# A DLRM tower on one core: GpSimd paces its gathers by a wait on every third landing instead of memsets, and the ids' broadcast is issued in four transfers

## The chip, the core and the metric

One core of a Trainium2 chip runs the whole program. The metric is the device time of one execution in microseconds; lower is better. The engines are TensorE (PE, with its weight loads shown as PEld), VectorE (DVE), ScalarE (ACT), GpSimd (POOL) and SyncE (SP). Each follows its own instruction stream, and they meet only at semaphores. DMAs are issued here from SP, ACT and POOL.

## The reference

There are 2048 samples with 32 categorical fields each. Every field picks a row of 64 numbers from its own table (1000 to 125000 rows). The 496 dot products of pairs of these rows, and 16 dense features, go through three dense layers.

```python
e = jnp.stack([tbl_0[ids[:, 0]], ..., tbl_31[ids[:, 31]]], axis=1)
gram = jnp.einsum('bnd,bmd->bnm', e, e)
z = gram[:, rows, cols]                      # upper triangle, 496 numbers
h = jnp.concatenate([z, dense_ctx], axis=1)  # 512
h = jnp.maximum(h @ W_top1 + b_top1, 0.0)
h = jnp.maximum(h @ W_top2 + b_top2, 0.0)
y = h @ W_top3
```

## The kernel before

The batch is cut into 8 steps (`SUPERS`) of 256 samples (two tiles of 128). For each step the 32 embeddings of each sample are brought into `rows[:, parity]` (two buffers, by the parity of the step), in 32 slots that form 8 groups of 4.

Two different ways fill the slots.

- **Looked up.** 17 small tables (1000 or 1250 rows) lie in SBUF, split into three bfloat16 parts (`split_sb`). VectorE compares the ids, which were broadcast to 125 partitions (`place`), with a list of codes and writes one-hot matrices (`make_onehot`, L518, two instructions of half a table each). TensorE multiplies them with the parts (`look_up`, L308), and VectorE adds the three parts (`add_parts`, L526). This fills slots 0 to 16.
- **Gathered.** The 15 large tables stay in HBM. GpSimd issues an indirect DMA for each table and each tile (`gather`, L258), so 30 for a step and 240 in all. They fill slots 17 to 31, in that order, and raise the semaphore `rows_landed` of their parity and group when they land.

For the ids, the looked-up columns are written once as float16 into a scratch tensor in HBM. For each step SP then issues one DMA that repeats the step's 17 x 256 ids on 125 partitions (L235 for step 1, L231 in `refill_place` for the later ones; ACT issues step 0's in two pieces, L470). `refill_place(s)` waits until the one-hots of step s-2 are made and stands behind the `pairs` moves on SP, so that it is issued in the transposes of step s-2. VectorE waits for it ahead of the first one-hot of a step (L514), near the end of that same step s-2.

TensorE is always one step ahead with the look-ups. A step s on TensorE has three stretches: first 8 groups of transposes (L294) with one look-up of step s+1 ahead of each but the first; then gram batches (L323) with ten more look-ups; then the dense layers of step s-1 (L335, L345, L352). TensorE waits for `rows_landed` ahead of a group's transposes (L283). The last step has no look-ups; its last group of transposes, then its gram batches and the layers, are the tail of the program. Steps 1 to 6 run in a loop of three passes on every engine but GpSimd, whose stream is written out.

GpSimd's stream is the gathers of all steps in order. A gather of step s waits for `turned_drained` of step s-2 where a group begins. Behind each gather stands a memset of 384 columns of a tensor that nobody reads (`pause`, L265). Each memset waits for the memset before it. On POOL the next gather comes behind the memset. At its end GpSimd issues six of the last `pairs` moves (L197).

SP also carries the weights at the start, and for each step the sixteen moves from `folded` to `pairs` (L197) and four small dense loads (L224), behind `refill_place`.

Of the kernel before, what the change touches and what calls it, by code (L numbers as in the profile page):

```python
# [10 lines left out]
P = 128  # L11
TILES = 2
SUPER = TILES * P
# [10 lines left out]
GROUP_F = 4  # L24
GROUPS = FIELDS // GROUP_F
# [9 lines left out]
UNITS = len(LOOKED_UP)  # L35
# [3 lines left out]
TP = 125  # L39
# [8 lines left out]
RING = 4  # L48

FIRST_PIECES = [(0, 4), (4, UNITS)]  # L50
PIECE_OF = [p for p, (a, b) in enumerate(FIRST_PIECES) for _ in range(a, b)]

TURN_UNITS = [[]] + [[u] for u in range(GROUPS - 1)]
# [3 lines left out]
READY_MADE = 3  # L57
assert READY_MADE < RING and READY_MADE <= UNITS and not any(GRAM_UNITS[SLOTS - READY_MADE + 1:])
SP_MOVES = 10
PAUSE = 384  # L60
MOVES = [(i, jq) for i in range(QUAD) for jq in range(QUAD)]
LAYER1_BEFORE, LAYER2_BEFORE, LAYER3_BEFORE = (4, 5), 6, 7

# [31 lines left out]
def build(nc, ids, tables, dense, w1, b1, w2, b2, w3, identity, second, looked_ids, codes, out):  # L95
    fp32, i32, bf16, fp16 = mybir.dt.float32, mybir.dt.int32, mybir.dt.bfloat16, mybir.dt.float16
# [4 lines left out]
    with ctx:  # L101
        def sb(name, shape, dt):
            return ctx.enter_context(nc.sbuf_tensor(name, shape, dt))
# [4 lines left out]
        def sem(name):  # L108
            return ctx.enter_context(nc.semaphore(name))
# [6 lines left out]
        h1 = sb("h1", [P, OT1, SUPER], fp32)  # L116
        h2 = sb("h2", [P, OT2, SUPER], fp32)
        y = sb("y", [1, BATCH], fp32)
        pause = sb("pause", [P, PAUSE], fp32)
        w1_sb = sb("w1_sb", [P, CHUNKS, HIDDEN1], fp32)  # L120
        w2_sb = sb("w2_sb", [P, OT1, HIDDEN2], fp32)
        w3_sb = sb("w3_sb", [P, OT2], fp32)
# [9 lines left out]
        place = sb("place", [TP, 2, UNITS, SUPER], fp16)  # L132
        scratch = nc.dram_tensor("ids_scratch", (SUPERS, UNITS, SUPER), fp16)
# [19 lines left out]
        rows_landed = [[sem(f"rows_landed_{p}_{g}") for g in range(GROUPS)] for p in range(2)]  # L153
# [24 lines left out]
        scratch_stored = sem("scratch_stored")  # L178
        place_first = [sem(f"place_first_{p}") for p in range(len(FIRST_PIECES))]
        place_loaded = [sem("place_loaded_even"), sem("place_loaded_odd")]  # L180
# [4 lines left out]
        onehot_ready = sem("onehot_ready")  # L185
        lookup_ready = sem("lookup_ready")
        looked_up = sem("looked_up")
        paused = sem("paused")
        folds_begun = sem("folds_begun")
        grams_begun = sem("grams_begun")  # L190
        block = ctx.enter_context(nc.Block())
# [4 lines left out]
        def move_cells(engine, i, jq, parity):  # L196
            return engine.dma_start(pairs[FIELDS * jq:FIELDS * (jq + 1), parity, i],  # L197
                                    folded[FIELDS * i:FIELDS * (i + 1), parity, i % SIDE, CHUNKS * jq:CHUNKS * (jq + 1), :])

        @block.sync  # L200
        def _(sp):
            sp.dma_start(index[:, 0], ids_v[0]).then_inc(first_index_loaded, 16)
            sp.dma_start(whole_ids, looked_ids).then_inc(whole_ids_loaded, 16)
            sp.dma_start(codes_sb[:], codes).then_inc(codes_loaded, 16)
            sp.dma_start(ident_sb[:], identity).then_inc(ident_loaded, 16)
            for u, f in enumerate(LOOKED_UP):
                sp.dma_start(whole[u], tables[f].rearrange("(p c) d -> p (c d)", p=TP)).then_inc(whole_loaded[u], 16)
            sp.wait_ge(ids_halved, 1)
            sp.dma_start(index[:, 1:], ids_v[1:].rearrange("s p t f -> p s t f")).then_inc(index_loaded, 16)
            sp.dma_start(second_sb[:], second).then_inc(second_loaded, 16)  # L210
            for to, of in ((w1_sb, w1), (b1_sb, b1), (w2_sb, w2), (b2_sb, b2), (w3_sb, w3)):
                sp.dma_start(to[:], of).then_inc(weights_loaded, 16)

            def rearrange_pairs(s, parity, own=len(MOVES)):

                sp.wait_ge(second_copied, GRAM_EMPTY + GRAM_BATCHES * (s + 1))
                for i, jq in MOVES[:own]:
                    move_cells(sp, i, jq, parity).then_inc(pairs_moved, 16)

                sp.wait_ge(pairs_moved, 16 * (len(MOVES) * s + own))  # L220
                if own < len(MOVES):
                    sp.wait_ge(moved_by_pool, 16 * (len(MOVES) - own))
                for jj in range(CHUNKS):
                    sp.dma_start(pairs[HALF + jj:P:FIELDS + CHUNKS, parity, :, jj, :],  # L224
                                 dense[s].rearrange("(a b) (i q) -> b a i q", b=CHUNKS, i=QUAD)[jj]
                                 ).then_inc(dense_placed[parity], 16)

            def refill_place(s, parity, of):

                sp.wait_ge(onehot_ready, FIRST_UNITS + UNITS * (s - 2))  # L230
                sp.dma_start(place[:, parity], scratch.ap()[bass.ds(of, 1)].to_broadcast([TP, UNITS, SUPER])  # L231
                             ).then_inc(place_loaded[parity], 16)

            sp.wait_ge(scratch_stored, 16)
            sp.dma_start(place[:, 1], scratch.ap()[1:2].to_broadcast([TP, UNITS, SUPER])).then_inc(place_loaded[1], 16)  # L235
            with sp.Fori(0, SUPERS // 2 - 1) as pair:
                refill_place(2 * pair + 2, 0, 2 * pair + 2)
                rearrange_pairs(2 * pair, 0)
                refill_place(2 * pair + 3, 1, 2 * pair + 3)
                rearrange_pairs(2 * pair + 1, 1)  # L240
            refill_place(SUPERS, 0, SUPERS - 1)
            rearrange_pairs(SUPERS - 2, 0)
            rearrange_pairs(SUPERS - 1, 1, own=SP_MOVES)
            sp.wait_ge(y_ready, Y_EMPTY + SUPERS)
            sp.dma_start(out.rearrange("b o -> o b"), y[:]).then_inc(y_stored, 16)
            sp.wait_ge(y_stored, 16)

        @block.gpsimd
        def _(pool):
            pauses = count()  # L250

            def gather(s, begin=UNITS):
                for slot in range(begin, FIELDS):
                    f = SLOT_FIELD[slot]
                    if s >= 2 and (slot == begin or slot % GROUP_F == 0):
                        pool.wait_ge(turned_drained, EMPTY + GROUPS * (s - 2) + slot // GROUP_F + 1)
                    for t in range(TILES):
                        nc.gpsimd.indirect_dma_start(  # L258
                            rows[:, s % 2, slot, t, :], None, tables[f][:, :],
                            bass.IndirectOffsetOnAxis(index[:, s, t, f:f + 1], 0),  # L260
                        ).then_inc(rows_landed[s % 2][slot // GROUP_F], 16)
                        before = next(pauses)
                        if before:
                            pool.wait_ge(paused, before)
                        nc.gpsimd.memset(pause[:], 0.0).then_inc(paused, 1)  # L265

            pool.wait_ge(first_index_loaded, 16)
            gather(0, begin=FIRST_UNITS)
            pool.wait_ge(index_loaded, 16)
            for s in range(1, SUPERS):  # L270
                gather(s)
            pool.wait_ge(second_copied, GRAM_EMPTY + GRAM_BATCHES * SUPERS)
            for i, jq in MOVES[SP_MOVES:]:
                move_cells(pool, i, jq, 1).then_inc(moved_by_pool, 16)
# [147 lines left out]
        def _(act):  # L422
# [45 lines left out]
            act.wait_ge(scratch_stored, 16)  # L468
            for piece, (a, b) in enumerate(FIRST_PIECES):
                act.dma_start(place[:, 0, a:b], scratch.ap()[0:1, a:b].to_broadcast([TP, b - a, SUPER])  # L470
# [19 lines left out]
        def _(dve):  # L490
# [18 lines left out]
            def make_onehot(s, u, parity, first=False, loads=None):  # L509

                if first:
                    dve.wait_ge(place_first[PIECE_OF[u]], 16)
                elif u == 0:
                    dve.wait_ge(place_loaded[parity], 16 * loads)  # L514
                half = SPAN[u] // 2
                for c in (0, half):
                    code = CODE_AT[SPAN[u]] + c
                    last = nc.vector.tensor_tensor(onehot[:, u % RING, c:c + half, :],  # L518
                                                   place[:, parity, u, :].unsqueeze(1).to_broadcast([TP, half, SUPER]),
                                                   codes_wide[:, code:code + half, :], ALU.is_equal)  # L520
                last.then_inc(onehot_ready, 1)
# [9 lines left out]
            def follow(s, units, parity):  # L531
                for u in units:
                    add_parts(s, u, parity)
                    if u + READY_MADE < UNITS:
                        make_onehot(s, u + READY_MADE, parity)
# [37 lines left out]
            for u in range(UNITS):  # L573
                if RING <= u < FIRST_UNITS:
                    add_parts(0, u - RING, 0, first=True)
                if u < FIRST_UNITS:
                    make_onehot(0, u, 0, first=True)
                if u + 1 < UNITS:
                    take_high(u + 1)
                low(u)  # L580
# [48 lines left out]
```

## Time and profile before

| | |
|---|---|
| median of 3 runs | 476.75 us (475.65 to 479.39) |
| profiled execution, its own time | 478.46 us |
| its span, first to last instruction | 476.7 us |
| PE busy | 406.9 us (85%) |
| POOL busy | 398.8 us (84%) |
| DVE busy | 306.5 us (64%) |
| ACT busy | 97.0 us (20%) |
| mean granted TensorE clock | 0.946 of full |

The busy shares say that two engines are nearly full. The chain of work that ended last and the list of waits say which of them sets the end. Times in a timeline are microseconds from the start of the span; in a row the first number is the start, the second the length, and the bracket tells how long the engine had been idle and what ended that.

### The profile page before, as it was taken

The page shows a single profiled execution, that of the slowest core. Times are in us where ns is not written, and L with a number is a line of the kernel's source. Part 1 is how long each engine was busy: PE and PEld are TensorE (multiplying, and loading weights), DVE is VectorE, ACT ScalarE, POOL GpSimd, SP SyncE. Part 2 cuts the span into 40 slices and gives each one's busy share as a digit, 9 for nine tenths or more (in the row PEclk, how much of TensorE's full clock was granted, in tenths as well). Part 3 has the DMA queues.
Part 4 walks back from the last instruction along what each step waited for, and adds up shares of the span by engine and source line. Part 5 has one row for each costly group of instructions (what it writes and reads, how often), then busy time and mean ns, then how long its engine had stood idle before and what let it go on. Part 6 is the DMA issues. An engine that isn't in the chain of part 4 may idle for free.

```text
span 476.7 us, 12826 instructions
## 1 busy us (share of the span) xinstructions
PE 406.9 (85%) x5394; PEld 373.1 (78%) x5394; DVE 306.5 (64%) x494; ACT 97.0 (20%) x176; POOL 398.8 (84%) x490
## 2 busy tenths in 40 slices
PE   6298888998389998994999979984999989993987
PEld 5287788998389797973999779963999789973765
DVE  2499987998558388831898297831998289720200
ACT  2244311212101221120311221020311221130212
POOL 7999999998999999998999899998999999986200
PEclk9689999999779999996999998995999999998999
DMA  4534633102321241124111241124101231111010
GB/s 109 144 139 146 203 123 100 22 17 65 65 73 20 67 79 53 23 64 95 43 21 37 49 110 22 29 59 111 26 17 41 56 102 20 44 43 19 23 26 1
DMA packets 21443, 29.87 MB, mean 63 GB/s; under 512 B 9530, under 2 KB 13818, under 8 KB 20257
## 3 DMA queue, kind: packets, MB, share of 16 engines
q1 hardware_dynamic: 13110, 19.78, 12.5%
q0 software_dynamic: 7872, 8.08, 10.8%
q8 instruction: 48, 0.79, 0.8%
q10 hardware_dynamic: 404, 1.16, 0.6%
q14 instruction: 9, 0.07, 0.0%
HBM read 24.72 MB, written 0.08 MB: 52 GB/s over the span
## 4 chain that ended last, share of the span: by engine, by line
POOL 83%; issue 9%; PE 4%; SPq 2%; DMA 2%; DVE 0%; ACT 0%; DVEq 0%
POOL rows L258 61%; POOL pause L265 22%; PE mlp_ps L335 2%; SPq L197 1%; PE gram_ps L323 1%; PE mlp_ps L345 1%; DMA rows<-tbl,index 1%; PE gram_ps L359 0%; SPq L224 0%; DMA pairs<-folded 0%; DMA index<-ids 0%; DMA pairs<-dense 0%; DVE folded L504 0%; ACT folded L434 0%; PE turn_ps L294 0%
## 5 line engine op out<-in xcount | busy, mean ns | idle before, releaser
L258 POOL DMA_INDIRECT rows<-tbl,index x240 | 290.6, 1211 | 41.8 <-issue 39.3
L308 PE MATMUL turn_ps<-split_sb,onehot 125*128 125x192 bf16 x2432 | 225.8, 252 | 16.7 <-DVE split_sb L563 13.9
L308 PEld LDWEIGHTS turn_ps<-split_sb,onehot 125*128 125x128 bf16 x2432 | 207.5, 100 | 23.9 <-DVE split_sb L563 18.3
L518 DVE TENSOR_TENSOR onehot<-place,codes_wide 125x1024 bf16<-125x1024 f16 (+1 forms) x278 | 194.4, 746 | 6.3 <-DMA place<-ids_scratch 6.3
L526 DVE TENSOR_REDUCE rows<-turn_ps 128x128 f32<-128x384 f32 x136 | 75.2, 554 | 57.3 <-PE turn_ps L308 56.2
L265 POOL MEMSET pause<- 128x384 f32 x240 | 105.5, 440 | 0.1
L294 PE MATMUL mlp_ps<-ident_sb,rows 128*128 128x128 f32 x240 | 39.5, 289 | 31.4 <-DMA rows<-tbl,index 15.5
L335 PE MATMUL mlp_ps<-pairs,w_sb 128*128 128x256 f32 x256 | 57.2, 381 | 1.8 <-DMA pairs<-dense 1.5
L412 ACT COPY emb_t<-mlp_ps 128x512 f32<-128x512 f32 x58 | 34.0, 585 | 118.0 <-PE mlp_ps L294 116.8
L294 PEld LDWEIGHTS mlp_ps<-ident_sb,rows 128*128 128x128 f32 x240 | 28.0, 148 | 36.1 <-issue 33.9
L335 PEld LDWEIGHTS mlp_ps<-pairs,w_sb 128*128 128x128 f32 x256 | 48.0, 190 | 8.9 <-DMA pairs<-dense 2.0
L497 DVE COPY y<-mlp_ps 1x256 f32 (+1 forms) x8 | 5.0, 626 | 71.9 <-PE mlp_ps L352 71.9
L434 ACT COPY folded<-gram_ps 128x512 f32<-128x512 f32 x32 | 18.7, 586 | 125.0 <-PE gram_ps L323 125.0
L359 PE MATMUL gram_ps<-ident_sb 128*128 128x128 f32 x242 | 34.4, 301 | 4.2 <-DMA ident_sb<-identity 4.2
L323 PE MATMUL gram_ps<-emb_t 64*64 64x64 f32 x2048 | 37.3, 223 | 0.7 <-DVE folded L504 0.7
L323 PEld LDWEIGHTS gram_ps<-emb_t 64*64 64x64 f32 x2048 | 33.2, 136 | 5.6 <-issue 5.6
L359 PEld LDWEIGHTS gram_ps<-ident_sb 128*128 128x128 f32 x242 | 31.2, 157 | 4.2 <-DMA ident_sb<-identity 4.2
L504 DVE COPY_PREDICATED folded<-second_sb,gram_ps 128x512 f32<-128x512 int32 x32 | 23.1, 721 | 10.5 <-ACT folded L434 10.5
L345 PE MATMUL mlp_ps<-h,w_sb 128*128 128x256 f32 x128 | 28.9, 380 | 0.0
L429 ACT ACTIVATE h<-mlp_ps,b_sb 128x256 f32<-128x256 f32 x32 | 13.4, 470 | 67.8 <-PE mlp_ps L335 67.8
L345 PEld LDWEIGHTS mlp_ps<-h,w_sb 128*128 128x128 f32 x128 | 23.9, 190 | 3.7
L197 POOL DMA_DIRECT2D pairs<-folded x6 | 3.0, 520 | 11.5 <-DVE folded L504 11.5
(28 smaller groups left out, 78.5 us busy)
## 6 DMA issues: line engine op xcount, KB each, us to landing
place<-ids_scratch SPq DMA_DIRECT2D x8, 1062.5 KB
pairs<-folded SPq DMA_DIRECT2D x122, 32.0 KB
rows<-tbl,index POOLq DMA_INDIRECT x240
emb_t<-tbl SPq DMA_DIRECT2D x8, 250.0 KB
folded<-tbl SPq DMA_DIRECT2D x5, 312.5 KB
w_sb<-w SPq DMA_DIRECT2D x1, 1024.0 KB, 5.9
rows<-tbl SPq DMA_DIRECT2D x3, 312.5 KB
place<-ids_scratch ACTq DMA_DIRECT2D x1, 812.5 KB
```

Of the source, the lines that this page charges most:

```text
L258: nc.gpsimd.indirect_dma_start(rows[:, s % 2, slot, t, :], None, tables[f][:, :], bass.IndirectOffsetOnAxis(index[:, s, t, f:f + 1], 0),). ...
L265: nc.gpsimd.memset(pause[:], 0.0).then_inc(paused, 1)
L294: last = nc.tensor.transpose(turn_bank[g % banks][:, k, :], rows[:, parity, GROUP_F * g + k].rearrange("p t d -> p (t d)"), ident_sb[:])
L308: last = nc.tensor.matmul(turn_ps[:, u % 2].rearrange("p k b -> p (k b)")[:, t * PARTS * DIM:(t + 1) * PARTS * DIM], onehot[:, u % RING, c ...
L323: last = nc.tensor.matmul(gram_ps[FIELDS * i:FIELDS * (i + SIDE), k % 2, t, u].rearrange("p h ij -> p (h ij)"), e.rearrange("p b f -> p (b ...
L335: last = nc.tensor.matmul(mlp_ps[:, o // 2, o % 2, :], w1_sb[:, jj, P * o:P * (o + 1)], pairs[:, parity, :, jj, :], start=(jj == 0), stop= ...
L345: last = nc.tensor.matmul(mlp_ps[:, 0, o, :], w2_sb[:, k, P * o:P * (o + 1)], h1[:, k, :], start=(k == 0), stop=(k == OT1 - 1))
L359: nc.tensor.transpose(gram_ps[:, 0, 0].rearrange("p u h ij -> p (u h ij)")[:, 0:P], ident_sb[:], ident_sb[:])
L412: copy(emb_t[:, :, GROUP_F * g:GROUP_F * (g + 1)], turn_bank[g % banks].rearrange("p f b -> p b f")).then_inc(done, 1)
L504: nc.vector.copy_predicated(folded[:, parity, :, :, BATCH_Q * k:BATCH_Q * (k + 1)].rearrange("p i j (q t) -> p (i j) q t", t=TILES), secon ...
L518: last = nc.vector.tensor_tensor(onehot[:, u % RING, c:c + half, :], place[:, parity, u, :].unsqueeze(1).to_broadcast([TP, half, SUPER]), ...
L526: nc.vector.reduce_sum(rows[:, parity, u, :, :], turn_ps[:, u % 2].rearrange("p k b -> p (k b)")[:, 0:TILES * PARTS * DIM] .rearrange("p ( ...
```

## The change

The memset behind each gather, its tensor and its semaphore go. In their place GpSimd waits, behind every third gather (`AT_ONCE = 3`), until that gather and all earlier ones of its group have landed. The count runs over all 240 gathers, so there are 80 such waits, and since 30 is a multiple of three, the last gather of each step is always one that is waited for. The broadcast of the ids is issued as four DMAs (tables 0 to 3, 4 to 7, 8 to 11, 12 to 16) in a row from SP; VectorE still waits once, for all four. The first step's broadcast from ACT stays as it was.

```diff
 FIRST_PIECES = [(0, 4), (4, UNITS)]
+PLACE_PIECES = [(0, 4), (4, 8), (8, 12), (12, UNITS)]
-PAUSE = 384
+AT_ONCE = 3
@@ refill_place
                 sp.wait_ge(onehot_ready, FIRST_UNITS + UNITS * (s - 2))
-                sp.dma_start(place[:, parity], scratch.ap()[bass.ds(of, 1)].to_broadcast([TP, UNITS, SUPER])
-                             ).then_inc(place_loaded[parity], 16)
+                for a, b in PLACE_PIECES:
+                    sp.dma_start(place[:, parity, a:b], scratch.ap()[bass.ds(of, 1), a:b].to_broadcast([TP, b - a, SUPER])
+                                 ).then_inc(place_loaded[parity], 16)
@@ gather
                         ).then_inc(rows_landed[s % 2][slot // GROUP_F], 16)
-                        before = next(pauses)
-                        if before:
-                            pool.wait_ge(paused, before)
-                        nc.gpsimd.memset(pause[:], 0.0).then_inc(paused, 1)
+                        group = slot // GROUP_F
+                        landed[s % 2][group] += 1
+                        if next(issued) % AT_ONCE == AT_ONCE - 1:
+                            pool.wait_ge(rows_landed[s % 2][group], 16 * landed[s % 2][group])
@@ make_onehot
-                    dve.wait_ge(place_loaded[parity], 16 * loads)
+                    dve.wait_ge(place_loaded[parity], 16 * len(PLACE_PIECES) * loads)
```

On GpSimd, the first rows of the gather stream before (each DMA is an indirect gather of 128 rows):

```order
L258 DMA rows<-tbl,index 128x64 [waits first_index_loaded]
L265 MEMSET pause 128x384
L258 DMA rows<-tbl,index 128x64
L265 MEMSET pause 128x384 [waits paused]
L258 DMA rows<-tbl,index 128x64
```

And now, the same place, where a wait shown on a gather is carried out ahead of it:

```order
L261 DMA rows<-tbl,index 128x64 [waits first_index_loaded]
L261 DMA rows<-tbl,index 128x64 x2
L261 DMA rows<-tbl,index 128x64 [waits rows_landed_0_4]
L261 DMA rows<-tbl,index 128x64 x2
L261 DMA rows<-tbl,index 128x64 [waits rows_landed_0_4]
```

The memset between any two gathers is gone, and every third gather now starts only after the landing of the one ahead of it.

On SP, at the top of the loop, before: one broadcast, then the wait for the gram's copies and the sixteen moves.

```order
L231 ISA [waits onehot_ready]
L231 DMA place<-ids_scratch 125x4352
L216 ISA
L197 DMA pairs<-folded 32x256 [waits second_copied]
L197 DMA pairs<-folded 32x256 x15
```

And now:

```order
L231 ISA [waits onehot_ready]
L231 DMA place<-ids_scratch 125x1024
L231 ISA
L231 DMA place<-ids_scratch 125x1024
L231 ISA
L231 DMA place<-ids_scratch 125x1024
L231 ISA
L231 DMA place<-ids_scratch 125x1280
L215 ISA
L196 DMA pairs<-folded 32x256 [waits second_copied]
```

Three more DMA issues stand ahead of the moves; nothing else has moved.

## Rows read from the trace of the kernel before

**Rows 1.** The page: the chain of work that ended last, by line
```profile
POOL 83%; issue 9%; PE 4%; SPq 2%; DMA 2%; DVE 0%; ACT 0%; DVEq 0%
```
**Rows 2.** Waits: who waited for whom, us in total, times, longest
```profile
POOL rows L258 <- issue: 39.3, 239, 0.2
...
PE mlp_ps L294 <- DMA rows<-tbl,index: 15.5, 4, 9.3
...
PE turn_ps L294 <- DMA rows<-tbl,index: 8.0, 1, 8.0
```
**Rows 3.** Groups of instructions on POOL: count, busy us, mean ns, idle before
```profile
L258 POOL DMA_INDIRECT rows<-tbl,index x240 | 290.6, 1211 | 41.8 <-issue 39.3 <-DMA index<-ids 2.4
L265 POOL MEMSET pause<- 128x384 f32 x240 | 105.5, 440 | 0.1
```
**Rows 4.** Chain of work, its first pieces: start, us, what
```profile
0.75 1.85 DMA index<-ids
2.60 0.29 issue
2.88 2.02 POOL rows L258
```
**Rows 5.** Chain of work, at the last gather
```profile
436.45 0.17 issue
436.62 2.50 DMA rows<-tbl,index
```
**Rows 6.** Timeline of POOL, the last gather, then the six moves
```profile
436.62 0.95 POOL L258 DMA_INDIRECT rows<-tbl,index  x1 [0.17 <-issue]
...
449.51 3.02 POOL L197 DMA_DIRECT2D pairs<-folded  x6 [11.52 <-DVE folded L504]
```
**Rows 7.** Timeline of POOL, two gathers in transposes of step 2
```profile
174.43 1.16 POOL L258 DMA_INDIRECT rows<-tbl,index  x1 [0.17 <-issue]
175.59 0.44 POOL L265 MEMSET pause<- 128x384 f32 x1
176.19 1.16 POOL L258 DMA_INDIRECT rows<-tbl,index  x1 [0.16 <-issue]
```
**Rows 8.** Timeline of DVE, the same stretch
```profile
173.49 1.28 DVE L518 TENSOR_TENSOR onehot<-place,codes_wide 125x1024 bf16<-125x1024 f16 x2
174.77 0.56 DVE L526 TENSOR_REDUCE rows<-turn_ps 128x128 f32<-128x384 f32 x1
175.25 1.28 DVE L518 TENSOR_TENSOR onehot<-place,codes_wide 125x1024 bf16<-125x1024 f16 x2
```
**Rows 9.** Timeline of both engines, a run of six one-hot halves
```profile
203.52 3.69 DVE L518 TENSOR_TENSOR onehot<-place,codes_wide 125x1024 bf16<-125x1024 f16 x6
...
203.71 1.31 POOL L258 DMA_INDIRECT rows<-tbl,index  x1 [0.17 <-issue]
```
**Rows 10.** Timeline of POOL, while the tables are split
```profile
47.65 2.81 POOL L258 DMA_INDIRECT rows<-tbl,index  x1 [0.16 <-issue]
...
51.05 2.81 POOL L258 DMA_INDIRECT rows<-tbl,index  x1 [0.17 <-issue]
```
**Rows 11.** Gathers by stretch: length, POOL busy with them (count), clock, DMA
```profile
168.00:182.00 14.00, 9.22 (x9) 1.00 0.42 99
182.00:204.00 22.00, 14.83 (x13) 1.00 0.12 25
```
**Rows 12.** Timeline: a broadcast's issue on SP, and the last gathers of steps 1 and 4
```profile
124.68 0.28 SPq L231 DMA_DIRECT2D place<-ids_scratch  x1
...
125.18 1.34 POOL L258 DMA_INDIRECT rows<-tbl,index  x1 [0.17 <-issue]
...
280.84 1.17 POOL L258 DMA_INDIRECT rows<-tbl,index  x1 [0.17 <-issue]
```
**Rows 13.** Timeline of PE, the transposes that waited for these gathers
```profile
132.77 1.11 PE L294 MATMUL mlp_ps<-ident_sb,rows 128*128 128x128 f32 x4 [9.32 <-DMA rows<-tbl,index]
...
285.86 0.91 PE L294 MATMUL mlp_ps<-ident_sb,rows 128*128 128x128 f32 x4 [2.96 <-DMA rows<-tbl,index]
```
**Rows 14.** The queue's own waits on SP
```profile
SPq L197 <- DVE folded L504: 264.6, 8, 39.7
```

More of the change, by code:

```diff
@@ L118, in build @@
         y = sb("y", [1, BATCH], fp32)
-        pause = sb("pause", [P, PAUSE], fp32)
         w1_sb = sb("w1_sb", [P, CHUNKS, HIDDEN1], fp32)
@@ L187, in build @@
         looked_up = sem("looked_up")
-        paused = sem("paused")
         folds_begun = sem("folds_begun")
@@ L230, in refill_place @@
                 sp.wait_ge(onehot_ready, FIRST_UNITS + UNITS * (s - 2))
-                sp.dma_start(place[:, parity], scratch.ap()[bass.ds(of, 1)].to_broadcast([TP, UNITS, SUPER])
-                             ).then_inc(place_loaded[parity], 16)
+                for a, b in PLACE_PIECES:
+                    sp.dma_start(place[:, parity, a:b], scratch.ap()[bass.ds(of, 1), a:b].to_broadcast([TP, b - a, SUPER])
+                                 ).then_inc(place_loaded[parity], 16)
             sp.wait_ge(scratch_stored, 16)
-            sp.dma_start(place[:, 1], scratch.ap()[1:2].to_broadcast([TP, UNITS, SUPER])).then_inc(place_loaded[1], 16)
+            for a, b in PLACE_PIECES:
+                sp.dma_start(place[:, 1, a:b], scratch.ap()[1:2, a:b].to_broadcast([TP, b - a, SUPER])
+                             ).then_inc(place_loaded[1], 16)
             with sp.Fori(0, SUPERS // 2 - 1) as pair:
@@ L249, in _ @@
         def _(pool):
-            pauses = count()
+            issued = count()
+            landed = [[0] * GROUPS for _ in range(2)]
             def gather(s, begin=UNITS):
```

## The prediction

> **What bounds the kernel now.** Two engines are nearly full, so I read the chain of work first. 83% of the span lies on POOL [rows 1]. The list of waits agrees: in front of its 240 gathers POOL never waits for a drained buffer, only for 239 pauses "issue" that sum to 39.3 us, while TensorE waits for landings of gathers, 15.5 us in four places and 8.0 us at the last group [rows 2]. So POOL's stream runs without a stop from 2.88 us [rows 4] to the last gather at 436.62, which lands 2.50 us later [rows 5]; what follows is a fixed tail of some 37.5 us. A microsecond on POOL's stream is a microsecond of the kernel. Downwards that holds only as far as TensorE has waited for gathers: 15.5 + 8.0 = 23.5 us. A kernel whose POOL were free would therefore still take about 478.5 - 23.5 = 455 us.
>
> What is the stream made of? 240 gathers with a mean of 1.211 us, 240 memsets with 0.440 us, and a pause of 0.165 us ahead of a gather [rows 2, 3]; together 1.815 us for each gather, 5.44 us for three. A gather alone takes 0.95 us [rows 6]. The rest of its mean comes from VectorE. In the transposes of step 2 the gather of 174.43 ends at 175.59, and the pair of one-hots beside it ended at 174.77 [rows 7, 8]: it was held up until the pair was over, and then took 0.82 us. The next one, 176.19, ends at 177.35, again 0.82 us behind the end of a pair (175.25 + 1.28 = 176.53). The pitch of the gathers in this stretch, 1.76 us, is VectorE's and not the memset's. While the tables are split the pitch is 3.40 us for the same reason [rows 10]. Within a run of six halves a gather gets in after one of them, too: it began at 203.71 and took 1.31 us while the halves ran on until 207.2 [rows 9].
>
> **The change, part by part.** The sum stands against the profiled execution's own 478.46 us (span 476.7 and 1.8 around it); the median of the runs lies 1.7 us lower.
>
> *Memsets and their pauses go.* 105.5 + 39.3 = -144.8 us, if nothing takes the time.
>
> *80 waits come, 79 with a gather behind them.* The price of a wait has two parts. From the end of the gather's record to the landing: 436.62 + 2.50 = 439.12 against 436.62 + 0.95 = 437.57, so 1.55 us [rows 5, 6]. From a landing to the start of a gather that waits for it: the index landed at 2.60, the first gather began 0.29 us later [rows 4]. 79 x 1.84 = +145.4 us. The removal and the waits cancel nearly exactly: +0.6 us. Behind a waiting gather stand all later gathers, and nothing else.
>
> The Trainium skill (DMA: Bandwidth & Descriptors, Anatomy of one DMA) gives a DMA issued on GpSimd a fixed cost of about 2.0 us, most of it the receipt at the end; the rows here show 1.55 us behind the record and 2.50 us from its start. By an estimate with that 2.0 us in place of the 1.55 us the sum would be 36 us higher. The same page's rule for authors is to issue a DMA early and to wait late, which speaks against a wait right behind the issue.
>
> *Gaps between gathers that now follow each other.* No two gathers do so in this trace. Bounds: nothing, as in the six moves that POOL issued in 3.02 us, 0.50 each without a gap [rows 6], and 0.165 us as behind a memset. 160 gaps give 0 to +26 us; the moves are the nearer row, since no memset is between them. I take 0.02 us: +3 us.
>
> *VectorE's holds.* Where VectorE sets the pitch, taking the memset away gains nothing unless a gather now gets in between two halves. In the transposes a third gather ends 0.82 us behind the end of a pair; with 1.84 us the next is ready at 2.66, past the next opening at 1.76, and must take the one at 3.52. So three gathers take 7.04 us against 5.28 before, if no half lets one in; if one does, 5.28. With nine gathers in such a stretch [rows 11] and seven stretches there are 21 waits: 21 x (0 to 1.76) = 0 to +37 us. As halves do let gathers in [rows 9], I take a fifth: +7 us. In the gram stretch VectorE is less dense; its 13 gathers have a mean of 14.83 / 13 = 1.14 us [rows 11]. 0 to 0.6 us for each of some 28 waits is 0 to +17; I take +3. While the tables are split, a wait of 1.84 us fits under the pitch of 3.40 us, 0.82 + 1.84 = 2.66: nothing is gained or lost there.
>
> *Landings behind the broadcast.* The last gather of step 1 was over at 126.52, half a microsecond after SP issued a broadcast, and the transposes that needed it began at 132.77, 6.25 us later [rows 12, 13]. In step 4 it is 285.86 - 282.01 = 3.85 us. Two more such waits of TensorE are in the four of [rows 2]. These are landings of 4 to 6 us in place of 1.55, at just the gathers that will be waited for, as each step's last one is. Until now POOL passed them by. If the broadcast in four does not shorten them, they cost 2.3 to 4.7 us each, and with a neighbour 0 to +25 us over seven broadcasts; if its shorter rows (2 KB in place of 8.5 KB in a partition) let the gathers through, nothing. I take +5. At the start, tables and weights are in flight for 60 us; +1.
>
> *The split itself.* Three more issues on SP, of 0.28 us as the one in [rows 12], under a wait of SP for the fold that is up to 39.7 us long [rows 14], and the data is needed only at the step's end: 0. Without that cover it would be 1 us in each step.
>
> *Given back.* Where TensorE waits longer for POOL, VectorE is idle, and gathers are free of it: -2.
>
> Sum: 0.6 + 3 + 7 + 3 + 5 + 1 - 2 = +17.6, so 496.1 us for a profiled execution, and 494 for the median. The stall goes on being where it was, TensorE ahead of its last gathered groups, only longer.
>
> **The rivals.**
>
> *Slower* (the forecast): the waits cost what the memsets did, and holds and slow landings come on top. 494 us, 470 to 520 by the bounds taken together.
>
> *Nothing changes.* All small terms at their lower ends, +0.6 us, and the gathers slip between halves. For it: the near cancellation. Against it: four terms, none of them below zero by a row. 477 us.
>
> *Faster: back to back, a gather is shorter than 0.95 us.* Each gather of this trace follows a memset, so that 0.95 us may hold a turn from one kind of work to the other, or part of a hold may go. Two thirds of the gathers would profit. The point from which it decides is a mean, gap included, of (5.44 - 1.84) / 3 = 1.20 us. With a mean of 1.10 us the stream is 80 x 0.30 = 24 us shorter; TensorE's 23.5 us stops it at 455 us, and 463 is a fair middle. For it: the first gather and the first memset are much longer than the later ones (2.02 us, [rows 4]), so POOL does pay for what it has not just done. Against it: 0.95 us is the same all over the trace.
>
> *Slower by far: the landings stay behind the broadcast.* The upper ends of the holds and landings terms: +20 on each, near 520 us.
>
> That the change does not do what it says is excluded by the order of instructions.
>
> **How the numbers follow.** Slower 0.53 and slower by far 0.12, together 0.65; nothing changes 0.15; faster 0.20. Three runs of this kernel lie 0.8% apart, so 1% is about what a measurement can tell from no change. The range goes from 470, which leaves out the stronger half of the faster case, to 520, which leaves out the worst of the slow landings. The likeliest case's own range is 483 to 512.
>
> **What the profile will show.** Idle time in front of POOL's gathers, put down to the landing of `rows`, of about 79 x 1.84 = 145 us (right); under 120 us would say that a landing is faster than 1.55 us. The mean gather: 1.15 to 1.30 us; below 1.10 the faster rival has it. TensorE's waits for gathers above 35 us. In stretches where VectorE is idle, a group of three should take 4.69 to 5.0 us against 4.65 before. The waits behind a broadcast: near 2.5 us; with 4 to 6 us the split has done nothing for them. If POOL is no longer 80% of the chain, what I say of the bound is wrong.

## The result, and the profile of the changed kernel

The changed kernel takes 547.0 us in the median of 10 runs (541.9 to 550.6), against 478.7 us for the kernel before beside it: a ratio of 1.141, 95% interval 1.136 to 1.146. It is slower, as forecast, but by 68 us instead of 17, and outside the range that ended at 520 us. Ratios here and below leave out executions more than 1.5% above the fastest of their kernel, medians keep them; so the two can differ a little.

| | before | after |
|---|---|---|
| span of the profiled execution | 476.7 us | 545.6 us |
| POOL busy | 398.8 us (84%) | 277.1 us (51%) |
| PE busy | 406.9 us (85%) | 417.8 us (77%) |
| DVE busy | 306.5 us (64%) | 307.5 us (56%) |
| mean granted TensorE clock | 0.946 | 0.894 |

The chain of work that ended last, by engine and by line, in the page of the changed kernel, answers to [rows 1]:

```profile
DMA 39%; POOL 33%; issue 15%; PE 11%; SPq 1%; ACT 1%; DVE 0%; POOLq 0%; DVEq 0%
DMA rows<-tbl,index 38%; POOL rows L261 33%; PE turn_ps L311 4%; PE mlp_ps L338 3%; PE gram_ps L326 1%; PE mlp_ps L348 1%; SPq L196 1%; PE mlp_ps L297 0%; PE gram_ps L362 0%; PE mlp_ps L355 0%; SPq L223 0%; DMA pairs<-folded 0%; DMA index<-ids 0%; DMA pairs<-dense 0%; DVE folded L507 0%
```

The stream of gathers still sets the end: POOL's own 33% and the 38% of landings for which POOL waits belong together, and most of "issue" is POOL's as well. That is 71% of the span, less than the 80% below which the prediction wanted its reading of the bound withdrawn. The chain now runs over TensorE for some 40 us, from about 157 us on (PE has 11% instead of 4%), because of one gather that is put down to a drained buffer:

```profile
196.83 1.45 POOL L261 DMA_INDIRECT rows<-tbl,index  x1 [0.30 <-ACT emb_t L415]
```

Its idle time is 0.30 us, as ahead of the gathers that wait for nothing, so this buffer cost POOL's stream nothing. The table below settles it: the stream is 504.0 of 545.6 us, 92%, where it was 435.4 of 476.7, 91%. What the stream is made of now stands in the groups of POOL's instructions (count, busy us, mean ns, idle before and its releasers), to be read against [rows 3]:

```profile
L261 POOL DMA_INDIRECT rows<-tbl,index x240 | 273.9, 1141 | 232.8 <-DMA rows<-tbl,index 181.6 <-issue 48.5 <-DMA index<-ids 2.4
```

| POOL's stream, us | before | after | difference | forecast |
|---|---|---|---|---|
| gathers, busy | 290.6 | 273.9 | -16.7 | +8 (holds, less what is given back) |
| memsets | 105.5 | 0 | -105.5 | -105.5 |
| pauses "issue" ahead of a gather | 39.3 | 48.5 | +9.2 | -39.3 + 3 |
| waits for landings | 0 | 181.6 | +181.6 | 145.4 + 5 + 1 |
| sum | 435.4 | 504.0 | +68.6 | +17.6 |

The spans differ by 68.9 us, so the table holds the whole loss. In the list of waits TensorE's own waits for gathers went from 15.5 and 8.0 us [rows 2] to

```profile
POOL rows L261 <- DMA rows<-tbl,index: 181.6, 79, 5.5
...
PE mlp_ps L297 <- DMA rows<-tbl,index: 69.5, 10, 14.9
...
PE turn_ps L297 <- DMA rows<-tbl,index: 10.4, 2, 7.1
```

and, as the clock in the table above shows, TensorE was granted less of its clock. Both happen beside POOL's stream; the table closes without them.

The timeline of POOL shows the new rhythm where nothing disturbs it (start, length, and idle time ahead):

```profile
237.63 0.94 POOL L261 DMA_INDIRECT rows<-tbl,index  x1 [1.71 <-DMA rows<-tbl,index]
238.88 0.94 POOL L261 DMA_INDIRECT rows<-tbl,index  x1 [0.30 <-issue]
240.12 0.95 POOL L261 DMA_INDIRECT rows<-tbl,index  x1 [0.30 <-issue]
242.90 0.94 POOL L261 DMA_INDIRECT rows<-tbl,index  x1 [1.83 <-DMA rows<-tbl,index]
```

Three gathers take 242.90 - 237.63 = 5.27 us here. In the kernel before three undisturbed ones took 3 x (0.95 + 0.44 + 0.165) = 4.67 us [rows 3, 6]. Two things are in these lines. A wait is 1.71 to 1.83 us (61 of the 79 lie between 1.66 and 1.94), a little under the 1.84 us that I had put together from the rows of before. But between two gathers with nothing between them there are 0.30 us, where I had allowed 0.02 and bounded it at 0.165.

In two places a wait is much longer. At the start:

```profile
6.86 0.95 POOL L261 DMA_INDIRECT rows<-tbl,index  x1 [0.30 <-issue]
12.47 0.94 POOL L261 DMA_INDIRECT rows<-tbl,index  x1 [4.66 <-DMA rows<-tbl,index]
...
20.85 1.25 POOL L261 DMA_INDIRECT rows<-tbl,index  x1 [4.94 <-DMA rows<-tbl,index]
```

and so on, for six waits of 4.2 to 5.1 us up to 69.48 us, while tables and weights are being loaded and, ahead of the last of them, step 1's broadcast is issued (55.89 us); no run separates these. And seven times behind a broadcast of the ids from `refill_place`, the first time late in step 0 and then once in each of steps 1 to 6 (SP's issue, then POOL):

```profile
69.05 1.82 SPq L231 DMA_DIRECT2D place<-ids_scratch  x4
```
```profile
77.64 0.97 POOL L261 DMA_INDIRECT rows<-tbl,index  x1 [4.72 <-DMA rows<-tbl,index]
```
```profile
133.27 1.62 SPq L231 DMA_DIRECT2D place<-ids_scratch  x4
```
```profile
134.28 0.94 POOL L261 DMA_INDIRECT rows<-tbl,index  x1 [0.31 <-issue]
140.70 0.94 POOL L261 DMA_INDIRECT rows<-tbl,index  x1 [5.48 <-DMA rows<-tbl,index]
```

If all 79 waits took 1.75 us they would sum to 138 us. The six of the start are 17 us more than that, the seven behind a broadcast (4.6 to 5.5 us) 22 us more, and the rest 4.

### The profile page after: what moved, and what is told of

It reads as the page before. It is cut to its first block, busy times and chain, and to the rows that moved or that the text cites. A ratio compares the mean times of both kernels' runs of the same rounds, so it can differ in the third digit from the quotient of the medians.

```text
span 545.6 us, 12660 instructions
## 1 busy us (share of the span) xinstructions
PE 417.8 (77%) x5394; PEld 381.0 (70%) x5394; DVE 307.5 (56%) x494; ACT 97.0 (18%) x176; POOL 277.1 (51%) x250
## 4 chain that ended last, share of the span: by engine, by line
DMA 39%; POOL 33%; issue 15%; PE 11%; SPq 1%; ACT 1%; DVE 0%; POOLq 0%; DVEq 0%
DMA rows<-tbl,index 38%; POOL rows L261 33%; PE turn_ps L311 4%; PE mlp_ps L338 3%; PE gram_ps L326 1%; PE mlp_ps L348 1%; SPq L196 1%; PE mlp_ps L297 0%; PE gram_ps L362 0%; PE mlp_ps L355 0%; SPq L223 0%; DMA pairs<-folded 0%; DMA index<-ids 0%; DMA pairs<-dense 0%; DVE folded L507 0%
## 5 line engine op out<-in xcount | busy, mean ns | idle before, releaser
L261 POOL DMA_INDIRECT rows<-tbl,index x240 | 273.9, 1141 | 232.8 <-DMA rows<-tbl,index 181.6
L311 PE MATMUL turn_ps<-split_sb,onehot 125*128 125x192 bf16 x2432 | 232.9, 256 | 19.2 <-DVE split_sb L566 16.5
L311 PEld LDWEIGHTS turn_ps<-split_sb,onehot 125*128 125x128 bf16 x2432 | 213.7, 102 | 27.7 <-DVE split_sb L566 21.1
L529 DVE TENSOR_REDUCE rows<-turn_ps 128x128 f32<-128x384 f32 x136 | 75.0, 552 | 120.8 <-PE turn_ps L311 118.6
L297 PE MATMUL mlp_ps<-ident_sb,rows 128*128 128x128 f32 x240 | 42.8, 306 | 85.0 <-DMA rows<-tbl,index 69.5
L297 PEld LDWEIGHTS mlp_ps<-ident_sb,rows 128*128 128x128 f32 x240 | 29.8, 156 | 91.4 <-issue 81.8
L355 PE MATMUL mlp_ps<-h,w_sb 128*1 128x256 f32 x32 | 8.2, 378 | 4.5 <-ACT h L444 4.5
L297 PE MATMUL turn_ps<-ident_sb,rows 128*128 128x128 f32 x16 | 3.3, 353 | 10.4 <-DMA rows<-tbl,index 10.4
```

Source lines behind the costliest of these rows:

```text
L261: nc.gpsimd.indirect_dma_start(rows[:, s % 2, slot, t, :], None, tables[f][:, :], bass.IndirectOffsetOnAxis(index[:, s, t, f:f + 1], 0),). ...
L297: last = nc.tensor.transpose(turn_bank[g % banks][:, k, :], rows[:, parity, GROUP_F * g + k].rearrange("p t d -> p (t d)"), ident_sb[:])
L311: last = nc.tensor.matmul(turn_ps[:, u % 2].rearrange("p k b -> p (k b)")[:, t * PARTS * DIM:(t + 1) * PARTS * DIM], onehot[:, u % RING, c ...
L529: nc.vector.reduce_sum(rows[:, parity, u, :, :], turn_ps[:, u % 2].rearrange("p k b -> p (k b)")[:, 0:TILES * PARTS * DIM] .rearrange("p ( ...
```

## The experiments

### The two parts of the change, each alone

The broadcast in four, memsets kept (`split_only`):

```diff
-                sp.dma_start(place[:, parity], scratch.ap()[bass.ds(of, 1)].to_broadcast([TP, UNITS, SUPER])
-                             ).then_inc(place_loaded[parity], 16)
+                for a, b in PLACE_PIECES:
+                    sp.dma_start(place[:, parity, a:b], scratch.ap()[bass.ds(of, 1), a:b].to_broadcast([TP, b - a, SUPER])
+                                 ).then_inc(place_loaded[parity], 16)
```

> The kernel before with only the broadcast issued in four transfers; memsets stay, no waits on landings. If the waits on landings are the whole of the loss (my theory), this is the kernel before within 1%: 475 to 481 us, since POOL passes a slow landing by and TensorE only waits for the last group of a step. If the four transfers themselves cost something (rival: they hold the 16 DMA queues longer, or SP), it loses part of the 68 us, say over 485 us. If the shorter rows let gathers through, TensorE's waits for gathers fall from 23.5 us, with no gain in time, since POOL's stream stays as it is.

Measured: 478.2 us beside 478.3, ratio 0.999 (0.997 to 1.002). The split alone does nothing for the time. TensorE's waits for gathers are 14.2 and 6.3 us in its one profile, beside 15.5 and 8.0.

The waits alone, one broadcast (`waits_only`):

```diff
-PLACE_PIECES = [(0, 4), (4, 8), (8, 12), (12, UNITS)]
+PLACE_PIECES = [(0, UNITS)]
```

> The changed kernel with the broadcast back in one transfer per step. Theory: nearly all of the loss is here, 540 to 550 us. In the changed kernel the waits behind a broadcast are 4.6 to 5.5 us. If the split had helped them, this one is slower than the changed kernel and these waits are 6 us or more; if the split does nothing for a landing, both are equal within 1%; if the split hurts, this one is faster.

Measured: 548.0 us, ratio 1.144 (1.136 to 1.151) beside 1.141 of the changed kernel. The whole loss is here. POOL's list of waits says the same:

```profile
POOL rows L261 <- DMA rows<-tbl,index: 185.8, 79, 6.0
```

4 us more of waits than with the four transfers, in two single profiles, and no difference in time: the split does next to nothing for a landing. The seven waits behind a broadcast sum to 37 us here and to 34 there.

### Neither memsets nor waits

```diff
-AT_ONCE = 3
+AT_ONCE = 1000
-PLACE_PIECES = [(0, 4), (4, 8), (8, 12), (12, UNITS)]
+PLACE_PIECES = [(0, UNITS)]
```

> The changed kernel with no wait on a landing at all and one broadcast: neither memsets nor waits. Theory: gathers follow each other with 0.30 us between them, 1.14 + 0.30 = 1.44 us each against 1.815 before, so POOL's stream is up to 90 us shorter and TensorE becomes the bound: about 455 us, POOL waiting for drained buffers. Rival: something needs the pacing (many gathers at once hold up the DMA queues, or GpSimd waits for room), and the time stays at 475 us or above with gathers of 2 us and more.

Measured: 448.5 us, ratio 0.938 (0.932 to 0.945). It beats both kernels, by 30 and by 98 us. POOL's group of gathers:

```profile
L261 POOL DMA_INDIRECT rows<-tbl,index x240 | 268.0, 1117 | 93.3 <-issue 71.9 <-DMA index<-ids 16.0 <-ACT emb_t L415 5.4
```

71.9 us of "issue" for 236 gathers is 0.30 us each; a gather costs 1.12 + 0.30 = 1.42 us. And the chain that ended last, in the page:

```profile
PE 79%; DVE 7%; issue 6%; DMA 5%; SPq 2%; ACT 1%; DVEq 0%
```

TensorE is the bound now; POOL waits 58 us behind its last gather until its last moves may begin. Nothing in this kernel needs its gathers paced. The expected 455 us came from subtracting TensorE's waits for gathers from the time of before; it is 6 us less than that. The mean granted clock rose from 0.946 to 0.969; that this makes up the 6 us was not tested.

### What a memset really cost

```diff
-PAUSE = 384
+PAUSE = 8
```

> The kernel before with a memset of 8 columns in place of 384. It tells where the 0.30 us between two gathers come from. If they are the price of a gather behind a gather, a memset of about 0.1 us followed by the old 0.165 us gives 1.21 + 0.10 + 0.17 = 1.48 us a gather, stream 355 us, and TensorE bounds at about 455 us. If the rest of the memset is a fixed price, its mean stays above 0.3 us and the time is 462 to 472 us.

Measured: 450.9 us, ratio 0.943 (0.937 to 0.948), not told apart from the kernel without any. The timeline of POOL in a quiet stretch:

```profile
200.28 0.95 POOL L258 DMA_INDIRECT rows<-tbl,index  x1 [0.18 <-issue]
201.23 0.12 POOL L265 MEMSET pause<- 128x8 f32 x1
201.53 0.95 POOL L258 DMA_INDIRECT rows<-tbl,index  x1 [0.18 <-issue]
```

The pitch is 201.53 - 200.28 = 1.25 us, and it is 1.25 us as well in the changed kernel where two gathers follow each other (238.88 - 237.63). A short memset fits wholly into the 0.30 us that lie between two gathers anyway. So of the 0.605 us that a memset and its pause occupied in the kernel before, only 0.30 us were a price; the other 0.30 us come back as soon as the memset is gone.

### A wait where the landing is already over

GpSimd still waits for landings, in each group behind its third gather, but for the group before (the line that sets `issued_in` and `full` up is left out here):

```diff
-                        if next(issued) % AT_ONCE == AT_ONCE - 1:
-                            pool.wait_ge(rows_landed[s % 2][group], 16 * landed[s % 2][group])
+                        here = issued_in[0] = issued_in[0] + 1 if issued_in[1] == (s, group) else 1
+                        issued_in[1] = s, group
+                        if here == AT_ONCE and full:
+                            pool.wait_ge(*full.pop())
+                        if slot % GROUP_F == GROUP_F - 1 and t == TILES - 1:
+                            full.append((rows_landed[s % 2][group], 16 * landed[s % 2][group]))
```

> GpSimd still waits for landings, 31 times, but three gathers behind the one that has to have landed: in each group, behind its third gather, for the group before. Three gathers take 3 x 1.25 = 3.75 us, a landing 1.5 us, so that a wait finds its semaphore up, except behind a broadcast (5 us) and in the first 60 us. Theory: the price is the latency that a wait exposes and not the wait; within 1% of the unpaced kernel, 446 to 453 us. Rival: a wait on GpSimd costs of itself, some 1 us each: 31 us of stream, 455 us or more.

Measured: 447.3 us, ratio 0.934 (0.928 to 0.940), equal to the unpaced kernel. Of the 31 waits only seven made POOL stand, for 7.6 us in all:

```profile
POOL rows L261 <- DMA rows<-tbl,index: 7.6, 7, 2.4
```

The time alone would not show a price of these waits, since TensorE is the bound here and POOL waits 54.2 us behind its last gather. POOL's own list does: gathers, pauses and waits for landings sum to 272.0 + 69.8 + 7.6 = 349.4 us, beside 268.0 + 71.9 = 339.9 in the unpaced kernel, and the last gather begins at 362.52 us instead of 360.88. Of the 9.5 us, 7.6 are exposed latency; the expected rival, 1 us for each wait, would be 31. So a wait on GpSimd costs the latency that it exposes, and next to nothing else that these profiles show.

### Half the waits

```diff
-AT_ONCE = 3
+AT_ONCE = 6
```

> The changed kernel with a wait behind every sixth gather. By the ledger of the changed kernel: gathers 272 us, 200 gaps of 0.30 = 60 us, 39 waits of 1.75 = 68 us, and 3 early ones and up to 6 behind a broadcast with 3 us more = 27 us: a stream of 427 us against 435 us of the kernel before, so 465 to 470 us. If the gathers held at once (six instead of three) slow each other's landings, the waits are 3 us and the time is above 480 us.

Measured: 490.0 us, ratio 1.021 (1.014 to 1.029). I had expected 465 to 470.

```profile
L261 POOL DMA_INDIRECT rows<-tbl,index x240 | 281.4, 1172 | 167.5 <-DMA rows<-tbl,index 104.2 <-issue 61.0 <-DMA index<-ids 2.4
```

The ledger still closes: 281.4 + 104.2 + 61.0 = 446.6 us of stream, 11.2 more than before, and 488.7 of span, 12.0 more. The miss of some 20 us has two parts of 9 us: gathers of 281 instead of 272 us, and waits of 104 instead of 95. A wait costs 104.2 / 39 = 2.67 us in the mean here and 2.30 in the changed kernel. Most (25 of 39) are as short as before (1.7 to 1.9 us); in nearly every step one of 4.4 to 6.5 us follows a broadcast, as there, and weighs more among half as many. That six gathers slow each other's landings is therefore not seen. Why the gathers' own records are longer than expected stays open.

### The start without waits

```diff
-                        if next(issued) % AT_ONCE == AT_ONCE - 1:
+                        if next(issued) % AT_ONCE == AT_ONCE - 1 and s > 0:
```

> The changed kernel without the ten waits of step 0; waits from step 1 on as they were. In the changed kernel the first seven waits are 4.2 to 5.1 us each and step 1's gathers begin at 96 us. Theory: those 38 us are a loss of the start, when the tables' loads are in flight; without them step 1's gathers begin when their index is there (57.7 us in the unpaced kernel), and the kernel takes 507 to 512 us. Rival: the gathers of the start are not what the end hangs on, as later ones make up for it: above 530 us.

Measured: 529.0 us, ratio 1.092 (1.080 to 1.103) against 1.141 of the changed kernel: by the ratios 0.049 x 479 = 23 us better, by the medians 18, where I expected 35 to 40. Its four times spread from 520.6 to 532.6 us, and the profiled one is the longest. Part of the theory held, and neither it nor the rival fits the time. Step 1's gathers do begin at 56.9 us instead of 96. But then they run through what step 0's would have met, the splitting of the tables and a broadcast:

```profile
56.90 3.82 POOL L261 DMA_INDIRECT rows<-tbl,index  x1 [13.21 <-DMA index<-ids]
61.02 3.10 POOL L261 DMA_INDIRECT rows<-tbl,index  x1 [0.30 <-issue]
72.04 0.94 POOL L261 DMA_INDIRECT rows<-tbl,index  x1 [4.50 <-DMA rows<-tbl,index]
...
80.17 1.10 POOL L261 DMA_INDIRECT rows<-tbl,index  x1 [4.68 <-DMA rows<-tbl,index]
```

The first line shows POOL held for 13.2 us by the load of the other steps' index, then gathers of 3.10 us and more beside VectorE's work on the tables, some 2.2 us above the 0.95 of an undisturbed one, then slow landings.

### What holds a landing up behind the broadcast

First by partitions instead of by tables, so that more queues could share it (step 1's broadcast is cut in the same way):

```diff
-PLACE_PIECES = [(0, 4), (4, 8), (8, 12), (12, UNITS)]
+PLACE_PIECES = [(0, 112), (112, 125)]
@@ refill_place
-                    sp.dma_start(place[:, parity, a:b], scratch.ap()[bass.ds(of, 1), a:b].to_broadcast([TP, b - a, SUPER])
+                    sp.dma_start(place[a:b, parity], scratch.ap()[bass.ds(of, 1)].to_broadcast([b - a, UNITS, SUPER])
```

> The changed kernel, its broadcast cut not by tables but by partitions: one transfer to 112 partitions, one to the other 13, rows of 8.5 KB in each. Theory: one wait in each step is 4.6 to 5.5 us instead of 1.75 because the gather's share on a few DMA queues stands behind the broadcast, and a broadcast to 125 partitions uses few of the 16 queues; to 112 it can use all. Then the broadcast is over sooner, these six waits fall to 2 to 3 us, POOL's stream is 10 to 20 us shorter: 527 to 537 us. By the Trainium skill (DMA: Bandwidth & Descriptors, Why a DMA increments its semaphore by 16 and not by 1) 125 gives 5 queues and 112 gives 16. Rival: the length of the rows or the sheer bytes hold the gathers up, and it stays within 1% of 547 us.

Measured: 544.2 us, ratio 1.139 (1.130 to 1.148). Not told apart from the changed kernel, and the sum of POOL's waits is the same, 181.6 us:

```profile
POOL rows L261 <- DMA rows<-tbl,index: 181.6, 79, 7.7
```

The seven waits behind a broadcast sum to 33 us beside 34 and are still 3.3 to 6.4 us, not the 2 to 3 that the theory asked for. So few queues are not what makes these waits long. How many queues either broadcast used, no trace here shows. Then with a quarter of the bytes (from step 2 on; step 1's broadcast stays whole):

```diff
-                for a, b in PLACE_PIECES:
+                for a, b in [(p, p + 1) for p in range(4)]:
```

> The changed kernel, but a step's broadcast brings the ids of 4 of the 17 looked-up tables only, in four transfers of one table each (62.5 KB each, 250 KB instead of 1062.5 KB); the others keep stale ids, so the looked-up embeddings of 13 tables are those of an earlier step. All engines' instructions are as many and as long. Theory: the one wait in each step that is 4.6 to 5.5 us stands behind the bytes of the broadcast, however they are cut; with a quarter of them it falls to 1.75 to 2.5 us, and seven steps give back 15 to 22 us: 525 to 532 us. Rival: these long waits come from something else that happens then (the loop's restart, instruction fetches, the moves), and they stay; the time is within 1% of the changed kernel.

Measured: 525.9 us, ratio 1.099 (1.094 to 1.104) against 1.141, 20 us less than the changed kernel. Around the issue behind which a wait was 5.48 us, the waits are now 1.69 and 1.68 (the issue on SP, then POOL):

```profile
133.17 1.61 SPq L231 DMA_DIRECT2D place<-ids_scratch  x4
```
```profile
134.73 0.94 POOL L261 DMA_INDIRECT rows<-tbl,index  x1 [1.69 <-DMA rows<-tbl,index]
...
139.85 0.94 POOL L261 DMA_INDIRECT rows<-tbl,index  x1 [1.68 <-DMA rows<-tbl,index]
```

and the wait of 4.72 us late in step 0, behind the broadcast at 69.05 us, is 1.74:

```profile
74.54 0.94 POOL L261 DMA_INDIRECT rows<-tbl,index  x1 [1.74 <-DMA rows<-tbl,index]
```

The waits sum to 162.4 us instead of 181.6:

```profile
POOL rows L261 <- DMA rows<-tbl,index: 162.4, 79, 5.0
```

In the steps behind the first none is above 3.4 us. So it is the broadcast that a landing stands behind, and neither cutting it into four nor by partitions relieves it enough to be seen in the time. A quarter of it does. That this is the bytes and not the rows of 512 B that come with them is likely, since going from 8.5 KB to 2 KB a row had changed nothing in the time, but no run separates the two. How the queues share out broadcast and gathers, these runs do not settle.

### The candidate with the broadcasts cut by partitions

`refill_place` and step 1's broadcast are changed as in `spread_waits`, and VectorE's waits count the new pieces; of the rest:

```diff
-AT_ONCE = 3
+AT_ONCE = 1000
-PLACE_PIECES = [(0, 4), (4, 8), (8, 12), (12, UNITS)]
+PLACE_PIECES = [(0, 112), (112, 125)]
@@ step 0's broadcast, from ACT
-                act.dma_start(place[:, 0, a:b], scratch.ap()[0:1, a:b].to_broadcast([TP, b - a, SUPER])
-                              ).then_inc(place_first[piece], 16)
+                for c, d in PLACE_PIECES:
+                    act.dma_start(place[c:d, 0, a:b], scratch.ap()[0:1, a:b].to_broadcast([d - c, b - a, SUPER])
+                                  ).then_inc(place_first[piece], 16)
```

> The candidate: no memsets, no waits on landings, and every broadcast (step 0's from ACT too) cut at partition 112. The unpaced kernel is bound by TensorE and, at the start, by step 0's broadcast, whose first piece lands 9.1 us after its issue and holds up VectorE's first one-hot for 6.7 us. If 112 partitions go out over more queues, that piece lands in 4 to 6 us and the kernel gains 3 to 5 us: 443 to 446 us. If the tables' loads beside it are what holds it up, it stays at 446 to 449 us.

Measured: 452.2 us, ratio 0.947 (0.943 to 0.951), against 0.938 (0.932 to 0.945) with whole broadcasts. VectorE's wait for the first broadcast fell from 6.8 (unpaced kernel) to 5.1 us, and still nothing came of it; the two intervals overlap, and the kernel is, if anything, slower. The version to keep is the unpaced one with one transfer, from which `group_back` is not told apart.

## Why the prediction was right in its sign and wrong in its size

**What bounds the kernel: right.** POOL's stream decided before and after; its difference, 68.6 us, is the difference of the spans, 68.9. That TensorE bounds below it was right too, at 448 instead of 455 us. The sign was in part luck. The "near cancellation" did not exist: with the gaps counted, the exchange of memsets for waits is by itself a loss of 138 + 48.5 - 144.8 = 42 us. And the largest part of the forecast loss, +10 us of holds, went the other way; the sign held through the gaps and the slow landings, which the sum had as +3 and +6.

**"Memsets and their pauses go: -144.8 us": the step that failed, together with the next one.** The sentence "if nothing takes the time" was the weak place, and "Gaps between gathers that now follow each other" is where the number went wrong: 160 gaps at 0.02 us, bounded by 0 and 0.165. They are 0.30 us, 48.5 us in all and not 3. The row of the six moves was the wrong neighbour: moves follow each other without a gap, gathers do not. And the 0.165 us behind a memset was no upper bound, since part of the 0.30 us passed under the memset. The run with the memset of 8 columns shows it: the same pitch of 1.25 us. Where nothing else stands between the gathers, removing a memset yields 0.30 us, 72 us for 240, and not 145. Here, where 79 of the gaps lie under a wait, the sum of the two terms was 45 us too low, and it alone takes the sum from 17.6 to 63.

**"80 waits come, 79 with a gather behind them: +145.4 us": right.** 1.66 to 1.94 us where undisturbed, 138 us in all at 1.75; of that some 1.5 us lie between a record's end and the landing, and 0.26 us between the landing and the next gather. In the chain of work an undisturbed gather is

```profile
240.12 2.52 DMA rows<-tbl,index
242.65 0.26 issue
```

The Trainium skill (DMA: Bandwidth & Descriptors, Anatomy of one DMA) gives 2.0 us for the fixed cost of a DMA issued on GpSimd, setup and completion together. By that it stands beside the 2.52 us from the record's start, and not beside the 1.55 us for which the prediction's estimate put it; the trace is above it, and the measurement decides. The Trainium skill's rule (the same page, Rules for kernel authors) is to issue early and to wait late. It holds in this kernel: the same kind of wait three gathers later cost POOL 7.6 us in 31 waits, and the kernel takes 447.3 us.

**"Landings behind the broadcast: +5, at most +25": mis-sized.** They are seven waits of 4.6 to 5.5 us and cost 22 us. I took the lower part because shorter rows might let gathers through; they do not, as the kernel with one broadcast has the same time. The rows of before had said 3.9 to 6.2 us, and I should have used them. (The gather of 125.18 us was over 1.8 us behind the issue of the broadcast, not half a microsecond: that is where it began.)

**"At the start ... +1": mis-sized.** Six waits of 4.2 to 5.1 us cost 17 us. I looked at the pitch of the gathers there, 3.40 us, and said that a wait of 1.84 us fits under it; the wait was not 1.84 us while tables and weights were in flight.

**"VectorE's holds: +7 and +3": wrong in sign.** The mean gather fell from 1.211 to 1.141 us, -16.7 us, just under the 1.15 to 1.30 forecast. A likely reason, which no run isolates, is what the prediction had put at -2: in the 80 us that TensorE waits for gathers VectorE waits too (its waits for look-ups, DVE on PE L308 and L311, rose from 56.2 to 118.6 us), and fewer gathers meet its pairs. It cannot be the only one, since unpaced gathers have a mean of 1.117 us, and no wait of TensorE for a gather stands in that kernel's list.

With these corrections the sum is 17.6 + 45 (gaps) + 17 (broadcast) + 16 (start) - 25 (holds) - 7 (undisturbed waits) + 4 (other waits) = 68 us.

**The rivals.** "Back to back, a gather is shorter than 0.95 us" fell: it is 0.94 to 0.95 us. "Slower by far" had the slow landings right, but its 520 us needed the holds as well, and the gaps, which were the largest part, were in no case. "Nothing changes" fell with the near cancellation. The range missed for two reasons. The gap, an unknown, was bounded above by a row that was itself part of something hidden. And 520 us was not the upper end of the prediction's own terms: 0.6 + 26 + 37 + 17 + 25 + 1 - 2 = 105 us put it at 583.

**The signs.** TensorE's waits for gathers, 79.9 us, were forecast above 35. A quiet group of three took 5.27 us where 4.69 to 5.0 was forecast, which is the gap again, and the waits behind a broadcast, 4.6 to 5.5 us, gave the sign that was named for a split that does nothing.

## What to carry to other kernels

A memset between two gathers on GpSimd hides the time that lies between two gathers anyway; its price is the pitch with it less the pitch without it, and a gap that follows an instruction of another kind is no bound for the gap between two gathers. A wait on a landing costs what it exposes: put behind the gather itself it was the whole latency, and more while a large transfer was in flight; put three gathers later it was nearly free (7.6 us in 31 waits). And where a stream bounds the kernel, try it first without any pacing: both ways of pacing were a loss here, by 30 and by 98 us.

## What the runs showed of the hardware that was not expected

- Two indirect gathers of 128 rows in a row on GpSimd start 1.25 us apart, 0.95 us of record and 0.30 us of nothing, and a memset of 8 columns between them (0.12 us and a pause of 0.18) changes nothing in that.
- The wait for a gather's landing is up to three times the usual one behind a broadcast of 1 MB (5.48 us against 1.7 to 1.9), and it is not helped by cutting the broadcast in four (547.0 against 548.0 us) or at partition 112 (544.2 us); with a quarter of the bytes, in rows of 512 B, it is gone (1.69 us at the same place, no wait above 3.4 us in the later steps).
- Step 0's broadcast cut by partitions held VectorE up for 5.1 instead of 6.8 us, but the kernel was not faster (452.2 against 448.5 us). Why was not settled.
